# Ages of edges carried by a spare row of the one-hots instead of by products of their own, and one-hots made a batch ahead

**Profile.** The page is one execution under the profiler, slowest core; times in us unless marked ns, Lnnn a source line. Parts: engine busy times, 40 slices in busy tenths (PEclk is TensorE's granted clock), DMA queues, the critical chain, the costliest instruction groups (busy, mean ns, idle before and its releaser), DMA issues.

```text
span 823.4 us, 23296 instructions
## 1 busy us (share of the span) xinstructions
PE 740.2 (90%) x7985; PEld 542.3 (66%) x7985; DVE 749.3 (91%) x2459; ACT 647.1 (79%) x1615; POOL 540.0 (66%) x554
## 2 busy tenths in 40 slices
PE   3879999999999889999999989999998999998994
PEld 3845555555554667777777767777776777777773
DVE  7989888898895789999999999999999999999995
ACT  2158787877881478888998889888988898988998
POOL 3036666666614777777777777777777777777750
PEclk9969999999999999999999999999999999999998
DMA  2001111111104267877888778778777777787883
GB/s 79 2 27 41 34 35 41 28 41 30 39 23 132 75 204 237 242 239 244 239 248 246 245 234 250 244 232 251 236 238 230 240 241 249 243 251 229 245 254 137
DMA packets 79554, 139.48 MB, mean 169 GB/s; under 512 B 18272, under 2 KB 19308, under 8 KB 79436
## 3 DMA queue, kind: packets, MB, share of 16 engines
q1 hardware_dynamic: 62476, 110.50, 40.4%
q0 software_dynamic: 16960, 27.48, 14.6%
HBM read 86.04 MB, written 51.87 MB: 167 GB/s over the span
## 4 chain that ended last, share of the span: by engine, by line
DVE 34%; PE 30%; issue 15%; POOL 7%; ACT 7%; DMA 6%; ACTq 0%; SPq 0%; DVEq 0%; POOLq 0%
PE bank L737 9%; POOL xg L527 7%; DMA xg<-in_x,table 6%; DVE stats L1002 5%; DVE oh_s L891 5%; PE bank L660 4%; DVE sel L986 4%; DVE oh_t L893 4%; DVE rest L984 4%; ACT y L1109 3%; DVE xl L989 3%; PE bank L707 3%; PE bank L711 3%; PE bank L709 3%; PE bank L553 2%
## 5 line engine op out<-in xcount | busy, mean ns | idle before, releaser
L527 POOL DMA_INDIRECT xg<-in_x,table x417 | 415.7, 997 | 149.9 <-issue 129.4
L1109 ACT ACTIVATE y<-h,shift,rstd 128x128 f32<-128x128 f32 x784 | 321.5, 481 | 25.6 <-DVE shift L1013 25.5
L737 PE MATMUL bank<-wT,aggT 128*128 128x128 f32 x1568 | 228.7, 289 | 0.0
L737 PEld LDWEIGHTS bank<-wT,aggT 128*128 128x128 f32 x1568 | 191.4, 193 | 27.6 <-issue 10.9
L709 PE MATMUL bank<-sel,rest 128*128 128x385 bf16 (+25 forms) x708 | 183.6, 261 | 0.0
L707 PE MATMUL bank<-sel,xg 128*128 128x385 bf16 (+25 forms) x708 | 176.4, 262 | 5.1 <-DVE xl L989 5.1
L711 PE MATMUL bank<-sel,xl 128*128 128x385 bf16 (+25 forms) x708 | 174.9, 261 | 0.0
L479 POOL DMA_INDIRECT place_scratch<-word_col,place_row x113 | 116.9, 1035 | 72.5 <-issue 36.6
L1002 DVE BATCH_NORM_STATS2 stats<-h 128x6 f32<-128x256 f32 x392 | 147.6, 417 | 0.2
L995 DVE TENSOR_TENSOR h<-bank,xt 128x512 f32<-128x512 f32 x196 | 133.5, 681 | 5.6 <-PE bank L737 5.2
L1094 ACT COPY aggT<-bank 128x512 f32<-128x512 f32 x196 | 110.4, 563 | 24.9 <-PE bank L711 24.9
(11 more groups left out here) (156 smaller groups left out, 743.6 us busy)
## 6 DMA issues: line engine op xcount, KB each, us to landing
xt<-in_x SPq DMA_DIRECT2D x195, 256.0 KB, 3.8
out<-y SPq DMA_DIRECT2D x195, 256.0 KB
xg<-in_x,table POOLq DMA_INDIRECT x417
hi_row<-hi_scratch SPq DMA_DIRECT2D x50, 128.0 KB
place_scratch<-word_col,place_row POOLq DMA_INDIRECT x113
place_scratch<-scattered SPq DMA_DIRECT2D x1, 417.0 KB, 3.6
scattered<-place_scratch SPq DMA_DIRECT2D x1, 417.0 KB, 3.3
src_rows<-in_src SPq DMA_DIRECT2D x1, 192.0 KB
```

The lines of the kernel that those rows point to most:

```text
L527: nc.gpsimd.indirect_dma_start(out=xg[:, m, k], out_offset=None, in_=x, in_offset=bass.IndirectOffsetOnAxis(ap=table[:, period * LISTS + k ...
L737: last = nc.tensor.matmul(OUT[u % RO][:, nodes[j]], aggT[:, u % RO, nodes[j]], wT[:], start=False, stop=True, skip_group_check=True)
L1109: nc.scalar.activation(y[:, u, j], h[:, u, j], ACT.Identity, bias=shift[:, u, j:j + 1], scale=rstd[:, u, j:j + 1]).then_inc(s_y, 1)
```

**Starting point.**

| | us |
|---|---|
| median of 3 runs | 825.57 (823.94 to 828.13) |
| the profiled execution's own time | 825.23 |
| its span in the profile | 823.4 |
| TensorE busy | 740.2 (90%) |
| VectorE busy | 749.3 (91%) |
| ScalarE busy | 647.1 (79%) |
| GpSimd busy | 540.0 (66%) |

**Task.**

```python
messages = jnp.einsum('ei,oi->eo', x[col], W) + b
out = jax.ops.segment_sum(messages * agg_weight, row, num_segments=x.shape[0])
x = _layernorm(x + out, axis=-1)      # x is 100000 x 128, 50000 edges, edge_index = (src, dst)
```

**Modification.** The last 8 of 64 rows of each half of a transposed one-hot (`oh_hiT`) are always zero, since the high digit has 56 values. The changed kernel writes each edge's age, scaled to lie between 0.5 and 1, into the first of these rows (rows 56 and 120) by a DMA of 4 KB from a constant tile, so that the product of the one-hot with itself also adds the product of the two ages. ScalarE's bias, which was a constant, becomes a value for each partition, made from the age of the edge there. The two age products in each `same` are left out. `oh_hiT` has three buffers instead of two; VectorE makes the one-hots of batch k+1 in `rank(k)`, where it made those of batch k. TensorE waits for the age DMA instead of for VectorE. On the SyncE queue, the row loads and the age loads alternate, and the first age loads stand behind the row load of batch 2. VectorE's ten setup operations for the ages become four.

```diff
--- before.py
+++ after.py
@@
     PAD = 1 << 17
     FULL = 1 << 30
     RING = 8
+    HOTS = 3
+    SHARP = float(1 << 17)
     R = 8
     RO = 4
     RX = 2
     XR = 1
     AHEAD = 8
     EPS = 1e-5
-    assert NS > NB and 1 << SPAN_BITS == SPAN_N and 1 << LO_BITS == LO and CA <= KB * P and GN == 512 and NB <= 512 and N <= 1 << 17
+    assert HI < 64 and HC == 8 and NS > NB and 1 << SPAN_BITS == SPAN_N and 1 << LO_BITS == LO and CA <= KB * P and GN == 512 and NB <= 512 and N <= 1 << 17
 
     ctx = ExitStack()
     with ctx:
@@
         ident = sb("ident", [P, P])
         earlier = sb("earlier", [P, P])
         ident_bf = sb("ident_bf", [P, P], bf16)
-        age_row = sb("age_row", [P, P], bf16)
-        age_col = sb("age_col", [P, 4, P], bf16)
-        row_no = sb("row_no", [P, 1], i32)
-        first_row = sb("first_row", [P, 1])
-        second_row = sb("second_row", [P, 1])
-        first_part = sb("first_part", [P, 1])
-        second_part = sb("second_part", [P, 1])
-        row_gap = sb("row_gap", [P, 1])
-        half_step = sb("half_step", [P, 1])
+        ages = sb("ages", [P, 8, P], bf16)
+        age_of = sb("age_of", [P, 1])
+        age_square = sb("age_square", [P, 1])
+        age_bar = sb("age_bar", [P, 1])
@@
             oh_lo = sort_sb("oh_lo", [P, B, BC // 2, LO, 2], bf16)
             oh_hi = sort_sb("oh_hi", [P, B, BC // 2, HI, 2], bf16)
             hi_row = sort_sb("hi_row", [P, 2, HC * P], bf16)
-            oh_hiT = sort_sb("oh_hiT", [P, 2, HC * P], bf16)
+            oh_hiT = sort_sb("oh_hiT", [P, HOTS, HC * P], bf16)
             same_hi = sort_sb("same_hi", [P, 4, 4, P], bf16)
@@
         s_dec2 = sem("s_dec2")
         s_hrow = [sem(f"s_hrow{i}") for i in range(2)]
         s_hiT = sem("s_hiT")
+        s_ages = [sem(f"s_ages{i}") for i in range(HOTS)]
         s_prefix = sem("s_prefix")
         s_bnow = sem("s_bnow")
         s_same = sem("s_same")
@@
                     sp.dma_start(hi_row[half * 64:half * 64 + 64, k % 2], hi_scratch[first:first + HC * P].rearrange(
                         "(o n) -> o n", o=1).broadcast_to([64, HC * P])).then_inc(s_hrow[k % 2], 16)
 
+            def load_ages(k):
+                sp.wait_ge(s_hiT, k + 1)
+                sp.dma_start(oh_hiT[HI:HI + 65:64, k % HOTS], ages[HI:HI + 65:64].rearrange("p c e -> p (c e)")
+                             ).then_inc(s_ages[k % HOTS], 16)
+
             load_rows(0)
             load_rows(1)
             blank = place_scratch[0:P * NB].rearrange("(p t) w -> p (t w)", p=P)
@@
             sp.dma_start(excess_row[:].rearrange("o (h c) -> o h c", h=HI), excess[:]).then_inc(s_excess_row, 16)
             sp.wait_ge(s_spill, 1)
             sp.dma_start(spilled[:], spill_row[:, 0:NS].rearrange("o (h c) -> o h c", h=HI)).then_inc(s_spilled, 16)
+            sp.wait_ge(s_zero, 1)
+            load_rows(2)
+            load_ages(0)
+            load_ages(1)
             for k in range(2, B):
-                load_rows(k)
+                if k < B - 1:
+                    load_rows(k + 1)
+                load_ages(k)
             sp.wait_ge(s_scatter, 16 * SCATTERS)
             sp.dma_start(scattered[:].rearrange("p t w -> p (t w)"), blank).then_inc(s_scattered, 16)
 
...
@@
 
             def count(k, q, place_some):
 
-                hot = lambda i: oh_hiT[:, q, i % HC * P:(i % HC + 1) * P]
+                hot = lambda i: oh_hiT[:, k % HOTS, i % HC * P:(i % HC + 1) * P]
                 before = lambda i: before_now[:, q, i // HC, i % HC * LO:(i % HC + 1) * LO]
 
                 def counted(half):
@@
 
                     for both in (c, c + 1):
                         at_least(pe, s_samec, k * 4 + (both - 1))
-                        strip = slice(both % 2 * 64, both % 2 * 64 + 32)
-                        nc.tensor.matmul(SAME[both % 2][:], age_row[strip], age_col[strip].rearrange("p c e -> p (c e)"),
-                                         start=True, stop=False, skip_group_check=True)
                     for j in range(4):
                         for both in (c, c + 1):
                             i = tiles_of(both)[j]
                             rows = slice(both % 2 * 64, both % 2 * 64 + 64)
                             last = nc.tensor.matmul(SAME[both % 2][:, j * P:(j + 1) * P], hot(i)[rows], hot(i)[rows],
-                                                    start=False, stop=True, skip_group_check=True)
+                                                    start=True, stop=True, skip_group_check=True)
                             if j == 3:
                                 last.then_inc(s_same, 1)
 
@@
                 if k:
                     prefix()
                     carry(0)
-                pe.wait_ge(s_hiT, k + 1)
+                pe.wait_ge(s_ages[k % HOTS], 16 * (k // HOTS) + 16)
                 same(0)
                 if k == 0:
                     prefix()
...
@@
                 V.tensor_tensor(oh_lo[:, k], pairs(lo_col, LO), digits(LO), ALU.is_equal)
                 V.tensor_tensor(oh_hi[:, k], pairs(hi_col, HI), digits(HI), ALU.is_equal).then_inc(s_ohk, 1)
 
-            def first_hots(k):
-                dve.wait_ge(s_hrow[k], 32)
-                V.tensor_scalar(oh_hiT[:, k], hi_row[:, k], part_half[:], None, ALU.is_equal).then_inc(s_hiT, 1)
+            def hots(k):
+                dve.wait_ge(s_hrow[k % 2], 32 * (k // 2) + 32)
+                at_least(dve, s_q, k - HOTS + 1)
+                V.tensor_scalar(oh_hiT[:, k % HOTS], hi_row[:, k % 2], part_half[:], None, ALU.is_equal).then_inc(s_hiT, 1)
 
             dve.wait_ge(s_dst, 48)
             V.tensor_scalar(e2[:], dst_rows[:], 4, 16, LSR, LSL)
@@
             V.tensor_copy(turn[:, 4], dst_rows[:]).then_inc(s_rows, 1)
             V.tensor_copy(ident_bf[:], ident[:])
             V.tensor_tensor(part_half[:], part[:], upper_half[:], ALU.add)
-            after(V.tensor_scalar(row_no[:], part[:], 1.0, None, ALU.mult))
-            after(V.tensor_scalar(row_no[:], row_no[:], 31, None, AND))
-            after(V.tensor_copy(first_row[:], row_no[:]))
-            after(V.tensor_scalar(second_row[:], first_row[:], 1.0, None, ALU.is_equal))
-            after(V.tensor_scalar(first_row[:], first_row[:], 0.0, None, ALU.is_equal))
-            V.tensor_scalar(first_part[:], first_row[:], -1.0 / P, None, ALU.mult)
-            V.tensor_scalar(second_part[:], second_row[:], 1.0 / P, None, ALU.mult)
-            after(V.tensor_tensor(row_gap[:], first_row[:], second_row[:], ALU.subtract))
-            V.tensor_scalar(age_row[:], iota_nb[:, 0:P], first_part[:], second_row[:], ALU.mult, ALU.add)
-            V.tensor_scalar(age_col[:], iota_nb[:, 0:P].unsqueeze(1).broadcast_to([P, 4, P]), second_part[:], row_gap[:],
-                            ALU.mult, ALU.add).then_inc(s_zero, 1)
+            V.tensor_scalar(ages[:], iota_nb[:, 0:P].unsqueeze(1).broadcast_to([P, HC, P]), 0.5 / P, 0.5, ALU.mult, ALU.add)
+            after(V.tensor_scalar(age_of[:], part[:], 0.5 / P, 0.5, ALU.mult, ALU.add))
+            after(V.scalar_tensor_tensor(age_square[:], age_of[:], 0.25 / P, age_of[:], ALU.add, ALU.mult))
+            V.tensor_scalar(age_bar[:], age_square[:], -SHARP, -SHARP, ALU.mult, ALU.add).then_inc(s_zero, 1)
             after(V.memset(spill_row[:, 0:1], 0.0))
             dve.wait_ge(s_excess_row, 16)
             V.tensor_tensor_scan(spill_row[:, 1:NS + 1], excess_row[:], zero_row[:], 0.0, ALU.add, ALU.max
                                  ).then_inc(s_spill, 1)
-            first_hots(0)
-            first_hots(1)
+            hots(0)
+            hots(1)
             early = 4 * BC
             dve.wait_ge(s_cvt, 4)
             after(V.reciprocal(ratio_col[:, 0:early], w1_col[:, 0:early]))
@@
 
             def rank(k, q, hots_some):
 
-                if k > 1:
-                    dve.wait_ge(s_hrow[q], 32 * (k // 2) + 32)
-                    dve.wait_ge(s_q, k - 1)
-                    V.tensor_scalar(oh_hiT[:, q], hi_row[:, q], part_half[:], None, ALU.is_equal).then_inc(s_hiT, 1)
+                if 1 <= k < B - 1:
+                    hots(k + 1)
                 hots_some(0, BY_PE[k - 1] if k else 0)
                 if k == 1:
                     after(V.reciprocal(ratio_col[:, early:], w1_col[:, early:]))
@@
 
                     act.wait_ge(s_same, k * 4 + (c + 1))
                     nc.scalar.activation(same_hi[:, c].rearrange("p j e -> p (j e)"), SAME[c % 2][:], ACT.Sigmoid,
-                                         bias=half_step[:], scale=float(2 * P * P)).then_inc(s_samec, 1)
+                                         bias=age_bar[:], scale=SHARP).then_inc(s_samec, 1)
 
                 before(0)
                 scale_some(*part_of(k, 0))
```

(7 more changed lines are left out.)

**Estimate beforehand.** ScalarE was taken to bound 4.4 us of each 7.85 us sort batch and TensorE the other 3.4 us, with the batch unchanged. 825.6 + 2.7 (late start) - 1.2 (setup, cold products) gave about 827 us, range 820 to 831.

**After the run.** Run time stayed within half a per cent, up by 0.47%.

| | before | after |
|---|---|---|
| median of 13 runs each, us | 825.61 (823.62 to 828.13) | 829.10 (827.96 to 831.93) |
| ratio, 95% interval | | 1.0047 (1.0033 to 1.006) |
| span of the profiled execution | 823.4 | 829.3 |
| TensorE busy | 740.2 | 722.9 |
| first prefix copy (us from the span's start) | 43.54 | 45.82 |

The kernel became slower by 2.7 to 5.0 us, although TensorE had 17 us less to do. The interval lies clear of 1, so this small loss is real. The profiled execution of the changed kernel took 831.15 us of its own time, 2 us above the median, so the difference of the two spans, 5.9 us, overstates the difference of the kernels. Up to the first gather, where the sort is over, the pair differs by 4.03 us; the other 1.9 us lie in the second stage, which the change doesn't touch.

What follows compares the result with a forecast made beforehand.

Steps and rivals of the forecast that it cites:

- The saved work: Age products in the sort's batches: 0.85 us each batch, some 21 us of TensorE's work, claimed to save nothing in the loop.
- the rival by which TensorE holds this stretch: Prefix copy to fourth Sigmoid: TensorE, not ScalarE, holds it; batch near 7.1 us, kernel about 808 us; faster had chance 0.17.
- The stretch itself: Prefix copy to fourth Sigmoid in each sort batch: ScalarE works without a break for some 4.4 us.
- The late start: Start of the sort: first ages queue behind batch 2's row load, pushing TensorE's first carry 2.7 us later.
- the shorter setup and the dropped cold products: VectorE's setup and the cold age products of batch 0 and the last batches: together give back about 1.2 us.
- the prediction's sum: Whole kernel: 2.7 us lost at the first carry, less 1.2 us given back, added to 825.6 us.
- the loop, put at exactly nothing: Sort batches: Sigmoids, scalings and copies keep their lengths, so each batch keeps its 7.85 us.
- The stated rival of a slower kernel: TensorE's clock falls with its longer waits, making the kernel slower; no size given, slower had chance 0.18.

**Why the prediction was right, and which term was mis-sized.**

**The saved work was off the path.** 827 us were predicted, with a range of 820 to 831, and 829.1 were measured. The prediction said that the age products, 0.85 us a batch or some 21 us of TensorE's work, would save nothing in the loop, because ScalarE works without a break from its prefix copy (the copy with which its part of a batch begins) to the fourth Sigmoid and TensorE waits there. This was right, and it is the main cause of the outcome, that 17 us less work on TensorE gave no gain. A batch without a pause takes 7.85 us before and after; with the products put back without a use it took 7.86 us; with one Sigmoid doubled instead it took 8.58 us and the kernel 24 us more. TensorE's placing products idled 25.1 us instead of 7.8. So the rival by which TensorE holds this stretch, and the kernel falls to 808 us, is out. The stretch itself, put at 4.4 us, is 4.6 us in the trace (216.77 to 221.37). One measurement doesn't fit a saving of nothing: the kernel with the products put back took 831.83 us, by the ratios some 4 us more than the changed one. The first batches, at a low clock, explain 1.7 us of these in the trace; the rest isn't explained.

**The loss of some 4 us has two parts of about equal size: the sort starts later, and its loop pauses more.** At the end of the sort the changed kernel was 4.03 us behind, 1.94 us of them already at batch 3.

**The late start.** The first ages are copied by a DMA that stands on the queue behind a row load of 256 KB, and TensorE waited 3.53 us for them; the first prefix copy moved from 43.54 to 45.82 us. The prediction had put 2.7 us for this at TensorE's carry, where 2.2 were measured, and 1.2 us back from the shorter setup and the dropped cold products, where 0.3 came back by batch 3. Batch 3 was reached 1.94 us late, and the prediction's sum was 1.5. Two runs show that a late start is paid almost in full. The late wait alone, put into the kernel before, gave a ratio of 1.005 (1.0032 to 1.0068), with a first copy 3.6 us late and a first gather (the end of the sort) still 3.2 us late; the start was delayed more there than by the change. With the first ages loaded early in the changed kernel the ratio went from 1.0047 (1.0033 to 1.006) to 1.0022 (1.0001 to 1.0043), about half of the loss.

The Trainium skill, in "DMA: Bandwidth & Descriptors", section "Anatomy of one DMA — SWDGE (gpsimd) path", gives a DMA on GpSimd's path a fixed cost of about 2.0 us, beside a part that grows with its bytes. Here the queue was SyncE's, and the copy of 4 KB took 2.35 us from the start of its issue (42.04) to the product that used it (44.39), row loads ahead of it on the queue included; that is near the page's figure, though not the same path.

**The term that was mis-sized is the loop, put at exactly nothing.** "The batch keeps its 7.85 us" holds for a batch without a pause; the mean batch took 7.94 us before and 8.06 after. In front of some prefix copies the signal of TensorE's carry (the product that the copy waits for) came late: 7 times by 0.24 us before the change and 11 times by 0.35 us after it, 2.2 us more in this pair of executions. Together with the 0.4 us by which the start was put too low, that is why 829.1 us were measured and not 827. The number of pauses isn't fixed: in six executions, of the changed kernel and of variants that copy the ages in every batch too, there were 8 to 13. A sign of the pauses stood in the trace before the change: from 80 to 225 us ScalarE waited 28.7 us for the carries of 18 batches, where 1.50 us each would have made 27.0.

**What stays open** is the source of the pauses. They came with the age products put back (9 times), with a small product behind the carry (11), and with TensorE waiting for its carry before it went on (8), so what follows the carry isn't it. In that last run TensorE, too, was released 0.33 us later in a batch with a pause (0.62 us after the start of the carry against 0.29), so the lateness is the carry's and not ScalarE's. With the ages written once, no age DMA in the loop and VectorE's one-hots split in two operations, there was none, and the kernel was level with the one before, 0.9997 (0.9983 to 1.0011). That is clear of the changed kernel's ratio, but not of the 1.0022 (1.0001 to 1.0043) with the early ages alone. Whether the DMAs or the shift of VectorE's work did it was not separated.

**The granted clock** moved the early batches too. Its rows for one stretch, before (first) and after (us, PE busy, PEld, DVE, ACT, POOL, then the granted clock):

```profile
64.50:68.50 4.00, 3.71 (x47) 2.29 (x47) 3.75 (x17) 3.96 (x11) 3.08 (x4) 1.00 0.04 7
```

```profile
64.50:68.50 4.00, 3.83 (x26) 1.78 (x27) 4.00 (x18) 3.60 (x10) 3.09 (x4) 0.57 0.24 67
```

Before the change TensorE was granted 2.4 GHz there; after it mostly 1.2 GHz, behind 6.5 us in which it was busy for 4.16 us instead of 5.34. The step from batch 2 to batch 3 took 10.36 us instead of 9.36, so 1.0 of the 1.3 us that the dropped products gave back in the cold batches was lost again. That is one pair of executions: in the changed kernel with TensorE waiting for its carry, the same step took 9.05 us and the one before it 10.90 instead of 9.90. The stated rival of a slower kernel, a clock that falls with TensorE's longer waits, wasn't seen in the loop, where the granted clock was 1.00 from 75 to 236 us before and after the change.

**What to carry to other kernels.**

When two engines pass work to each other, first find for each stretch of the loop which engine works through it without a gap; work taken from the other one there turns into waiting, however much of it there is. Then look at what the change adds at the loop's entry: a small copy behind a large load cost a wait of 3.5 us here, and a loop without slack carries a late start nearly undiminished to the end. For a constant that lives in a spare row, try writing it once, beside the data: here that variant was level with the kernel before (0.9997), while the changed kernel, which copies it anew for each batch, was 0.5% slower. The runs don't separate the missing copies from what else that variant changed.

**What the runs showed of the hardware.**

- A memset of GpSimd held up VectorE: with a memset of 1.79 us added (from 6.87 us on), a VectorE operation that had taken 1.44 us took 3.18 us, and the counts stood 1.75 us later. In both kernels it ended 0.28 us after GpSimd's last memset of the group, and the next operation of the same shape took 0.41 us; so the wait is inside the recorded length. Clearing the same tile on ScalarE left the counts at 33.91 us. The Trainium skill, in "SBUF — State Buffer", section "SBUF: two separate sides", says of the port pair that VectorE and GpSimd share that it is an exclusive lock, for an operation of VectorE in a two-port mode among others, and that the other engine fully blocks. These traces agree as far as they go: the operation was held to the end of the memsets; in which mode it ran, no row shows.
- What waits for a matmul can be released late though the matmul's start and length in the rows are the same: by 0.24 us in the kernel before (1.74 us of idle time against 1.50), by 0.35 us in the changed one (1.85 against 1.50). Where TensorE waited for the same product, it was released late as well (0.62 us after the product's start against 0.29). The ends of matmuls are modelled in the rows, so these don't tell whether the product or its signal was late.
- ScalarE, idle 22% of the span, had no slack in the sort: a second Sigmoid of 0.68 us in each batch made the batch 0.73 us longer.
